# Value matmuls in four column tiles, and another route for two small stores of a fused transformer block

## What was changed

The value matmuls of one step become 12 of 32 columns of weights (and so 32 rows of the result) in place of 6 of 64. The magnitudes are taken in every third step in place of every second, and the totals and thresholds move with them. The four modulation rows, which lie as columns of a 128 x 32 tile, are turned by one TensorE matmul against the identity, copied out by VectorE, and stored by ScalarE as 32 rows of 128 numbers; stores and loads of totals and rows go from GpSimd's queue to ScalarE's.

```diff
 NA, NM, NQ = 96, 32, 96
-A_AT = [2 * g + 1 for g in range(NA)]
+A_AT = [3 * g + 1 for g in range(NA)]
 M_AT = [4 * m + 1 for m in range(NM)]
 Q_AT = [140 + 9 * g for g in range(NQ)]
-TOT_AT = [64 * (j + 1) + 3 for j in range(3)]
-TH_AT = [64 * (j + 1) + 19 for j in range(3)]
-ROWS_AT = 134
+TOT_AT = [96 * (j + 1) + 3 for j in range(3)]
+LOAD_AT = [96 * (j + 1) + 23 for j in range(3)]
+TH_AT = [96 * (j + 1) + 31 for j in range(3)]
+ROWS_AT, TURN_AT, TURNED_AT = 134, 148, 150
...
+def turn_rows():
+    pe.wait_ge(mrow_ready.sem, 1)
+    pe.wait_ge(og_ready.sem, 4)
+    mrow_T.up(pe.matmul(sum_ps[1][0:32, 0:128], mrow[:], identf[:],
+                        start=True, stop=True))
...
-for hh in range(2):
-    vcol = kc * 128 + 64 * hh
-    pe.matmul(o_ps[b % 2][64 * hh:64 * hh + 64, :],
-              vg[lp][t2][:, vcol:vcol + 64],
+for j in range(4):
+    hh = j // 2
+    vcol = kc * 128 + 32 * j
+    pe.matmul(o_ps[b % 2][32 * j:32 * j + 32, :],
+              vg[lp][t2][:, vcol:vcol + 32],
               rt[:, hh * 512:(hh + 1) * 512],
               start=(pi == 0 and kc == 0),
               stop=(pi == 2 and kc == KC - 1),
-              tile_position=(0, 64 * hh))
+              tile_position=(0, 32 * j))
...
+if jt == TURN_AT:
+    turn_rows()
+if jt == 5 * KC:
+    pe.wait_ge(mrowT_ready.sem, 1)
...
+def store_total(j):
+    act.wait_ge(qtot_ready.sem, j + 1)
+    qtot_stored.up(act.dma_start(
+        out=d_qtot[j:j + 1, :].rearrange("o p -> p o"), in_=qtot[j][:]), 16)
+def load_total(j):
+    act.wait_ge(qtot_stored.sem, 16 * (j + 1))
+    if j >= 1:
+        act.wait_ge(qth_ready.sem, j)
+    qall_in.up(act.dma_start(
+        out=qall[:], in_=d_qtot[j:j + 1, :].to_broadcast([128, 128])), 16)
+def store_rows():
+    act.wait_ge(mrowT_ready.sem, 1)
+    mrow_stored.up(act.dma_start(
+        out=d_rows.rearrange("r (j p) -> (r j) p", p=128), in_=mrowT[:]), 16)
+def load_rows():
+    act.wait_ge(mrow_stored.sem, 16)
+    for r, row in enumerate((ga_bc, sbb_bc, cb1_bc, gb_bc)):
+        rows_in.up(act.dma_start(
+            out=row[:], in_=d_rows[r:r + 1, :].to_broadcast([128, E])), 16)
...
+if it - 4 in TOT_AT:
+    store_total(TOT_AT.index(it - 4))
+if it in LOAD_AT:
+    load_total(LOAD_AT.index(it))
+if it == ROWS_AT + 24:
+    store_rows()
+if it == ROWS_AT + 40:
+    load_rows()
...
+act.wait_ge(rows_in.sem, 64)
...
+if it == TURNED_AT + LEAD:
+    dve.wait_ge(mrow_T.sem, 1)
+    mrowT_ready.up(dve.tensor_copy(mrowT[:], sum_ps[1][0:32, 0:128]))
...
-def share_total(j):
-    pool.wait_ge(qtot_ready.sem, j + 1)
-    qtot_stored.up(pool.dma_start(
-        out=d_qtot[j:j + 1, :].rearrange("o p -> p o"), in_=qtot[j][:]), 16)
-    pool.wait_ge(qtot_stored.sem, 16 * (j + 1))
-    if j >= 1:
-        pool.wait_ge(qth_ready.sem, j)
-    qall_in.up(pool.dma_start(
-        out=qall[:], in_=d_qtot[j:j + 1, :].to_broadcast([128, 128])), 16)
-def share_rows():
-    pool.wait_ge(mrow_ready.sem, 1)
-    for r in range(4):
-        mrow_stored.up(pool.dma_start(
-            out=d_rows[r:r + 1, :].rearrange("o (j p) -> p (o j)", p=128),
-            in_=mrow[:, 8 * r:8 * r + 8],
-            allow_slow_non_contiguous=True), 16)
-    pool.wait_ge(mrow_stored.sem, 64)
-    for r, row in enumerate((ga_bc, sbb_bc, cb1_bc, gb_bc)):
-        rows_in.up(pool.dma_start(
-            out=row[:], in_=d_rows[r:r + 1, :].to_broadcast([128, E])), 16)
...
-for j in range(3):
-    if it == TOT_AT[j] + 2:
-        share_total(j)
-if it == ROWS_AT + 2:
-    share_rows()
...
-pool.wait_ge(rows_in.sem, 64)
```

More of the change, by code:

```diff
@@ L751, in build_program @@
             mrow = sb("mrow", [128, 32], st=p4)
+            mrowT = sb("mrowT", [32, 128], st=p4)
             msgn = sb("msgn", [128, 8], st=p4)
@@ L763, in build_program @@
             mrow_ready = Sig(nc, "mrow_ready")
+            mrow_T = Sig(nc, "mrow_T")
+            mrowT_ready = Sig(nc, "mrowT_ready")
             mrow_stored = Sig(nc, "mrow_stored")
```

## The computation

```python
mod = (_silu(c) @ wmod).reshape(4, 6, 1, -1)
sa, ca, ga, sb, cb, gb = (mod[:, i] for i in range(6))
ga = (2 * (ga >= 0) - 1) * jnp.maximum(jnp.abs(ga), 0.25)      # gb likewise
h = _layernorm(x) * (1 + ca) + sa
# attention, 16 heads of 64: softmax((h @ w_att_val) h^T / 8) v, then the output projection
x = x + ga * attention(h)
h = _layernorm(x) * (1 + cb) + sb
# FFN, inner width 4096: weights to -1, 0, +1 by a threshold taken from mean(abs(w)),
# activations to 8 bits; down(silu(gate) * up)
x = x + gb * ffn(h)
```

## Where the time went without the edit

| what | value |
|---|---|
| median time (3 runs) | 3363.08 us |
| the profiled execution's own time | 3352.89 us |
| span of the profile, slowest core (core 5) | 3351.4 us |
| busy in the span | TensorE 92%, VectorE 71%, ScalarE 50%, GpSimd 10% |
| TensorE busy, 600 to 650 us | 49.96 of 50 us |
| TensorE busy, 750 to 800, 800 to 850 us | 35.73 and 8.80 of 50 us |
| TensorE busy, 1500 to 1600 us | 99.93 of 100 us |

### Its profile

The page is one execution under the profiler, slowest core; times in us unless marked ns, Lnnn a source line. Parts: engine busy times, 40 slices in busy tenths (PEclk is TensorE's granted clock), DMA queues, the critical chain, the costliest instruction groups (busy, mean ns, idle before and its releaser), DMA issues. The chain is left out here.

```text
span 3351.4 us, 63485 instructions; the slowest of 8 cores (3332.0 to 3351.4 us)
## 1 busy us (share of the span) xinstructions
PE 3090.6 (92%) x23108; PEld 1233.8 (37%) x23108; DVE 2372.2 (71%) x2648; ACT 1673.5 (50%) x1873; POOL 320.7 (10%) x579
## 2 busy tenths in 40 slices
PE   0799988894799999999999999999999799999998
PEld 0344432331233333333333333333344344444444
DVE  5667736793688889888888888889856544445543
ACT  3454317793766666666666666666534322222221
POOL 1233222220210000000000000000000000000000
PEclk9999998996899999999999999999999899999999
DMA  6866428679633114113123131121164200000000
GB/s 215 255 213 216 156 85 267 193 227 117 194 82 105 52 44 115 46 47 106 50 79 80 44 110 52 47 75 61 36 223 132 88 20 20 26 26 26 26 26 26
DMA packets 176476, 335.64 MB, mean 100 GB/s; under 512 B 71168, under 2 KB 101312, under 8 KB 174384
## 3 DMA queue, kind: packets, MB, share of 16 engines
q0 software_dynamic: 58832, 200.79, 19.8%
q1 hardware_dynamic: 115040, 122.41, 13.4%
q10 hardware_dynamic: 2304, 8.39, 0.6%
HBM read 246.58 MB, written 79.71 MB: 97 GB/s over the span
## 5 line engine op out<-in xcount | busy, mean ns | idle before, releaser
L1068 DVE SCALAR_TENSOR_TENSOR plo<-p 128x1024 bf16<-128x1024 f32 x1024 | 1201.1, 1220 | 298.9 <-ACT p L955 295.4
L955 ACT ACTIVATE p<-s_ps,negCp 128x1024 f32<-128x1024 f32 x1024 | 1089.3, 1111 | 526.7 <-PE s_ps L864 526.3
L864 PE MATMUL s_ps<-qg,kg 64*128 64x512 bf16 x6144 | 767.9, 382 | 102.6 <-ACT p L955 90.4
L887 PE MATMUL o_ps<-p,vg 128*64 128x512 bf16 x4096 | 648.0, 396 | 0.0
L864 PEld LDWEIGHTS s_ps<-qg,kg 64*128 64x128 bf16 x6144 | 259.1, 95 | 599.7 <-issue 370.7
L887 PE MATMUL o_ps<-plo,vg 128*64 128x512 bf16 x2048 | 392.2, 380 | 13.8 <-DVE plo L1068 12.6
L370 PE MATMUL ring<-wvp,hp 128*128 128x512 bf16 x1536 | 340.1, 383 | 68.2 <-ACT wvp L438 59.1
L1470 PE MATMUL g_ps<-wg,kq2T 128*128 128x512 fp8e4 x1024 | 389.3, 380 | 1.6 <-PEq L1212 1.6
L1472 PE MATMUL u_ps<-wu,kq2T 128*128 128x512 fp8e4 x1024 | 389.2, 380 | 0.0
L899 PE MATMUL sum_ps<-p,onesb 128*32 128x512 bf16 x2048 | 330.3, 401 | 0.0
L899 PE MATMUL sum_ps<-plo,onesb 128*32 128x512 bf16 x2048 | 314.2, 385 | 0.0
(11 more groups left out here) (176 smaller groups left out, 2368.9 us busy)
## 6 DMA issues: line engine op xcount, KB each, us to landing
xn<-xs SPq DMA_DIRECT2D x32, 512.0 KB, 9.9
xb<-xT SPq DMA_DIRECT2D x8, 2048.0 KB, 20.1
d_h<-hp POOLq DMA_DIRECT2D x16, 1024.0 KB, 5.5
d_v<-vo POOLq DMA_DIRECT2D x64, 256.0 KB, 2.4
abuf<-wgT POOLq DMA_DIRECT2D x32, 512.0 KB, 6.2
dbuf<-wmodT POOLq DMA_DIRECT2D x32, 512.0 KB, 5.8
abuf<-wuT POOLq DMA_DIRECT2D x32, 512.0 KB, 6.0
dbuf<-wgT POOLq DMA_DIRECT2D x32, 512.0 KB, 4.9
```

Of the source, the lines that this page charges most:

```text
L864: mm = pe.matmul(s_ps[it % 2][:, hh * 512:(hh + 1) * 512], kg[lp][t2][base:base + 64, kc * 128:(kc + 1) * 128], qg[rp][t2][base:base + 64, ...
L887: pe.matmul(o_ps[b % 2][64 * hh:64 * hh + 64, :], vg[lp][t2][:, vcol:vcol + 64], rt[:, hh * 512:(hh + 1) * 512], start=(pi == 0 and kc == ...
L955: p_ready.up(act.activation(p32[it % NP][:], s_ps[it % 2][:], AF.Exp, bias=negCp[:, pair:pair + 1], scale=0.125))
L1068: plo_ready.up(dve.scalar_tensor_tensor(plo[it % NP][:], p32[it % NP][:], CENTRE, phi[it % NP], op0=AL.mult, op1=AL.subtract))
```

## Forecast, written ahead of the run

TensorE was taken as the limit in most of the attention stage, with early waits for exponentials. 87 us of waits minus 5 given back plus 20 from tile shapes made about 102 us, hence 3260 us, range 3205 to 3325.

## Measured

The kernel now needs 2.9% less time.

The changed kernel takes 3268.15 us (median of 4 runs, 3257.9 to 3269.43) against 3362.5 us before (median of 3, 3361.0 to 3363.08): a ratio of 0.9714, 95% interval 0.9689 to 0.9738, about 96 us less. In all comparisons of times here, runs in which one die was granted a lower clock than the other are left out, on both sides. The profiled execution took 3257.9 us, its span on the slowest core is 3256.3 us, and TensorE is busy 93% of it, VectorE 73%, ScalarE 51%, GpSimd 10%.

The account below looks back on a forecast made before the run.

Parts of the forecast that it names:

- two terms of the sum: Attention stage: 82 us from the early waits (87 less 5 given back), and 20 us from the value matmuls' equal tile shapes.
- the early stall would go: Attention, 500 to 900 us: nearly all of TensorE's 87.1 us wait for exponentials should go.
- the weight piece was late because GpSimd, which issues its load, was waiting for the rows: Early attention: ScalarE waited 74.3 us for wdT because GpSimd waited 46.2 us for rows and 41.9 us for totals.
- nearly all of the 87 us would be gained: Early attention: both waits leave GpSimd's queue, rows become 32 long runs, magnitudes thin; 87 us counted in the sum.
- The 5 us set aside: Attention: 5 us allowed back for ScalarE waiting for the stored totals itself, 16 steps after the store, and for the turn.
- a passage between equal shapes saves 0.07 us a pair, half of it lost again: Values to row sums: 0.31 to 0.24 us, 36 us over 512 pairs; slower value groups might cancel it; 20 us counted.
- the sequencer might not keep up with twice the value matmuls: Value groups on TensorE: at 0.30 us each, 184 us more, 3465 us in all; chance of ending slower 0.07.

## Looking back

### Why the prediction was right, and where its reasons were not

The time was forecast at 3260 us and came out at 3268.15. The main cause of the outcome is the early stall, and in it the scattered store of the modulation rows, 16 KB written in numbers of 4 bytes: it held GpSimd's queue and slowed the transfers beside it. With everything but the value tiles the kernel gained 61 us of the 96; with the new route of rows and totals alone 46; with the rows alone on that route about 42; with the magnitudes thinned alone 14; and with the rows merely stored as 32 long runs, 22 steps later but still from GpSimd's queue, about 31. The value tiles alone gained 33 us. By these middle values two terms of the sum were off in opposite directions, 82 forecast against 61 (interval 40 to 82) and 20 against 33 (19 to 47); that they nearly cancelled was luck.

**That the early stall would go: right.** TensorE's wait for exponentials between 500 and 900 us fell from 87.1 to 13.1 us.

**That the weight piece was late because GpSimd, which issues its load, was waiting for the rows: right for one long wait, wrong for the other.** ScalarE waits for a piece of the FFN weights (512 KB) to take magnitudes of, and TensorE then waits for ScalarE's exponentials. The list of waits showed ScalarE waiting for a piece and GpSimd waiting for a store, and the forecast chained them. The times in the kernel before bear the chain only in part. GpSimd's timeline on its slowest core, core 5:

```profile
792.34 0.54 POOL L1112 DMA_DIRECT2D qall<-d_qtot  x1 [24.96 <-DMA d_qtot<-qtot]
792.87 1.06 POOL L1095 DMA_DIRECT2D abuf<-wdT  x2
796.21 3.56 POOL L1118 DMA_DIRECT2D d_rows<-mrow  x4 [2.28 <-issue]
845.97 0.56 POOL L1124 DMA_DIRECT2D ga_bc<-d_rows  x1 [46.20 <-DMA d_rows<-mrow]
...
848.11 1.05 POOL L1095 DMA_DIRECT2D abuf<-wdT  x2
```

ScalarE's timeline on the same core:

```profile
831.96 1.06 ACT L946 ACTIVATE ajunk<-abuf 128x1024 bf16<-128x1024 f32 x1 [39.48 <-DMA abuf<-wdT]
...
858.02 1.06 ACT L946 ACTIVATE ajunk<-abuf 128x1024 bf16<-128x1024 f32 x1 [16.17 <-DMA abuf<-wdT]
```

Two pieces were already issued at 792.87, ahead of the rows' store at 796.21. ScalarE had the awaited one at 831.96, 14 us before GpSimd's wait for the rows ended. That piece was not waiting to be issued; it was under way for 39 us, beside the scattered store and the next pair's loads, while the median piece between 740 and 870 us took 7.0 us to land. GpSimd's earlier wait of 24.96 us for the total is in the chain: it kept those loads from going out sooner. The wait that ended at 858.02 does fit the forecast: its piece was issued at 848.11, right behind the rows, though its buffer had been free since 790.5. Every core shows both kinds. Of the 70 us that ScalarE waited for pieces in steps 128 to 159 (mean of the cores, waits over 1 us), 41 were for pieces issued before the wait for the rows began, and 29 for one issued only after it had ended.

That the scattered store slowed the transfers beside it is shown twice. With long rows left in GpSimd's queue, pieces issued at the same time (790 to 793 us, three cores each) were in use after 12 to 15 us, in place of 23 to 39 us before, and ScalarE's 70 us fell to 30. With the rows left scattered but moved to ScalarE's queue, GpSimd no longer waited for them, and yet the loads of the next pair's values, from SyncE's queue, took 51 to 88 us as before (54 to 81), against 42 to 45 with long rows. That kernel gained nothing; its store held ScalarE for 26 to 43 us in its issue. As long rows the store landed 2.8 us after its issue, against a median of 37.2 before. The long store also stands 22 steps later, behind the next pair's loads, and how much of the 31 us comes from the form and how much from the place is not shown. That the form counts elsewhere too, the totals suggest: 512 bytes each, still stored in numbers of 4 bytes and away from those loads, they took 7.8 to 20.3 us to land in the changed kernel.

The Trainium skill, "DMA: Bandwidth & Descriptors", section "Rules for kernel authors", says that a transfer strided in its last dimension becomes one descriptor per element and should be rearranged so that this dimension is contiguous. The landing times, 37.2 and 2.8 us, agree with the advice; as to the elements, the trace shows 4096 packets of 4 bytes for the store from ScalarE's queue, and for the same store from GpSimd's queue 64 packets of 256 bytes, without what a packet holds.

**That nearly all of the 87 us would be gained: mis-sized.** All but the value tiles brought 61 us. By blocks of 32 steps, counted from 0 (mean of the cores, without the value tiles), the stalled blocks 2 and 4 gave 10 and 66 us and the first 5. Given back were 6 and 4 us in blocks 3 and 6, where the first two totals now lie, and another 6 us over the other early blocks. Part of the latter is the new rhythm: with thinning alone an unstalled early block takes 57.3 in place of 56.4 us, perhaps since a magnitude every third step does not fit TensorE's pairs of steps. The 5 us set aside for what ScalarE would wait itself and for the turn stood against about 16 given back in all.

**That a passage between equal shapes saves 0.07 us a pair, half of it lost again: right in kind, too small.** A pair of steps ends with value matmuls and then row sums. The passage from the last value group to the row sums went from 0.31 to 0.21 us, and the value groups did not slow down (two still take 0.45 us). That is 51 us in 512 pairs (0.10 x 512); 33 were measured. In the late part it comes to about 0.08 us a pair (28 us over 352 pairs). There part of the saving went into a wait that was small before: TensorE's wait for the low halves that VectorE makes (`plo`), 900 to 2400 us on core 5, rose from 9.0 to 16.5 us. In the early part the changed kernel is only 5 us ahead of the same kernel with wide value tiles (590.5 against 595.3, one trace each, in which the cores lie 20 us apart), where ten blocks at the late part's 1.3 us each would give 13: what an unstalled block gains there (56.1 against 57.3 us in block 1) is partly lost again in block 6 (62.9 against 60.2). That the passage is the cause, and not a quicker narrow matmul, was shown by reordering a pair of the kernel before so that it changes shape twice more: 96 us slower, 0.19 us a pair.

The Trainium skill, "TensorEngine Tiling (Array Packing)", section "Key Properties", states that changing the tiling mode drains TensorE. The trace agrees, and gives the price here: 0.30 to 0.34 us from group to group across a change of shape, 0.22 to 0.24 within one.

**That the sequencer might not keep up with twice the value matmuls: did not happen in the steady part** (0.22 us a group). Early it may have had a small relative: waits of TensorE that look like waits for instructions, told at the end.

What stays open, besides form and place of the store: how the 14 us of thinning divide between fewer pieces in flight and the second total moved away from the next pair's loads. Moving that total by 16 steps, on the new route, brought block 4 (steps 128 to 159) from 82.3 to 72.2 us but the whole kernel only about 7 us, inside the uncertainty.

### What to carry to other kernels

Two waits that overlap in a profile are not yet a chain: look up, for each late transfer and on more than one core, when it was issued and when it landed, before blaming the queue that issues it; here 29 of the 70 us were for a piece held behind the rows, and 41 for pieces issued before them. A small tensor stored in numbers of 4 bytes cost far more than its bytes here, in whichever queue it stood, and the loads of other queues paid too; turned first, with one TensorE matmul and one copy, it landed in 2.8 us. Where TensorE works with column tiles, give neighbouring groups of matmuls the same tile shape and keep those of one shape together: a change of shape cost about 0.1 us each time, and it is paid in every turn of the loop.

### What the runs showed that was not expected

The 16 KB of rows, 4096 packets of 4 bytes in the trace when stored from ScalarE's queue, held ScalarE for up to 42.6 us in the issue alone; from GpSimd's queue, as 64 packets of 256 bytes, the same four issues took 3.56 us together and the cost lay in the landing.

With narrow value tiles TensorE has 29,254 matmuls in place of 23,108, and in the early part, when the transfers were slow, it sometimes idled with no releaser that the profile shows. The longest such gap on core 5 of the kernel after, on TensorE's timeline:

```profile
888.27 0.41 PE L902 MATMUL o_ps<-plo,vg 128*32 128x512 bf16 x4
900.09 0.59 PE L914 MATMUL sum_ps<-p,onesb 128*32 128x512 bf16 x1 [11.41 <-issue]
```

A 16 KB packet of instructions began at 897.03 us and took 1.9 us, one of 8 KB at 898.40 took 0.9, and TensorE went on at 900.09: it looks like a wait for instructions. Of the 26 such gaps over 2 us in the kernel after and with the value tiles alone, on all cores, 24 ended 0.9 to 1.6 us after a 16 KB packet of instructions had ended. Between 500 and 1150 us such gaps came to 1.2 to 18.6 us on a core in the kernel after and 3.2 to 18.8 us with the value tiles alone; the kernel before had none, all but the value tiles at most 3.1 us. Thinning alone, without narrow tiles, had one of 15.5 us on one core, so the additional instructions are not the only reason. No run changed the fetch itself, so that it is the cause is not shown.
